# One-hot masks of the token lists: made in layer 2, two experts ahead, in place of layer 1, one expert ahead

**Profile.** How to read it: one execution, slowest core, us unless ns; L and a number is a source line. 1 busy time by engine, 2 the same in 40 slices (tenths; PEclk the granted TensorE clock), 3 DMA queues, 4 the chain that set the end, 5 groups by cost and what they waited for, 6 DMA issues and landing times.

```text
span 788.3 us, 13856 instructions
## 1 busy us (share of the span) xinstructions
PE 702.8 (89%) x4463; PEld 506.2 (64%) x4464; DVE 581.1 (74%) x1293; ACT 370.4 (47%) x715; POOL 402.3 (51%) x434
## 2 busy tenths in 40 slices
PE   4699999899989989621798999999999999999996
PEld 3344445445544533520578889798897988979896
DVE  4856887978887866678597694976949769497661
ACT  3357586677757667352152351523515235152430
POOL 1045485757656576222417538275382763727415
PEclk9689999999999999555699999999999999999999
DMA  8553455458243561300305525255252452524303
GB/s 220 137 136 92 106 166 126 112 144 221 80 119 91 145 214 29 113 0 0 107 1 127 94 89 69 65 124 96 86 70 63 121 98 84 72 64 121 47 9 45
DMA packets 58693, 76.88 MB, mean 98 GB/s; under 512 B 7168, under 2 KB 46080, under 8 KB 58624
## 3 DMA queue, kind: packets, MB, share of 16 engines
q1 hardware_dynamic: 46368, 59.64, 27.7%
q0 software_dynamic: 12288, 16.79, 12.6%
HBM read 38.12 MB, written 16.78 MB: 70 GB/s over the span
## 4 chain that ended last, share of the span: by engine, by line
PE 76%; DVE 13%; issue 4%; POOL 4%; ACT 1%; DMA 1%; SPq 0%; DVEq 0%; POOLq 0%; ACTq 0%
PE bank L1290 23%; PE bank L1274 23%; PE bank L983 5%; PE bank L1002 5%; PE bank L1020 3%; PE bank L1016 3%; PE bank L967 3%; PE bank L1025 3%; DVE copies L1624 2%; DVE maxes L1397 2%; PE bank L1253 2%; PE bank L1040 2%; PE bank L954 1%; DVE kst L1363 1%; POOL sq L1847 1%
## 5 line engine op out<-in xcount | busy, mean ns | idle before, releaser
L1290 PE MATMUL bank<-w2s,hid 128*128 128x256 f32 x1536 | 193.2, 285 | 6.5 <-issue 6.4
L1290 PEld LDWEIGHTS bank<-w2s,hid 128*128 128x128 f32 x1536 | 186.5, 192 | 9.8 <-issue 9.5
L1274 PE MATMUL bank<-xt,w1s 128*128 128x512 f32 x768 | 188.7, 400 | 1.5 <-DVE xt L1762 1.5
L1847 POOL TENSOR_TENSOR sq<-ex 128x512 f32<-128x512 f32 x128 | 140.3, 1112 | 88.6 <-ACT ex L719 88.1
L1274 PEld LDWEIGHTS bank<-xt,w1s 128*128 128x128 f32 x768 | 142.9, 190 | 33.0 <-issue 1.9
L899 ACT ACTIVATE hact<-bank,b1c 128x512 f32<-128x512 f32 x128 | 88.2, 689 | 113.4 <-DVE hid L1778 57.7
L1397 DVE TENSOR_REDUCE maxes<-bank 128x3 f32<-128x462 f32 (+1 forms) x192 | 102.1, 580 | 24.3 <-PE bank L983 23.8
L1932 POOL TENSOR_TENSOR carrier<-carrier 128x1 f32<-128x1 f32 x72 | 35.8, 498 | 160.0 <-DVE tok_next L1739 118.4
L1952 POOL DMA_INDIRECT out_dram<-y,tok_now x64 | 100.0, 1562 | 13.8 <-issue 11.2
L1778 DVE TENSOR_TENSOR hid<-hact,hid 128x512 fp32r<-128x512 f32 x128 | 94.6, 739 | 1.2
L719 ACT ACTIVATE ex<-bank 128x512 f32<-128x512 f32 x128 | 72.5, 591 | 28.9 <-PE bank L1002 28.5
(11 more groups left out here) (189 smaller groups left out, 889.5 us busy)
## 6 DMA issues: line engine op xcount, KB each, us to landing
qs<-qhi SPq DMA_DIRECT2D x64, 128.0 KB, 2.6
w1raw<-w_dram SPq DMA_DIRECT2D x8, 1024.0 KB, 8.2
w2raw<-w_dram SPq DMA_DIRECT2D x8, 1024.0 KB, 5.4
ks<-kst SPq DMA_DIRECT2D x96, 48.0 KB, 1.9
xc<-x_dram SPq DMA_DIRECT2D x8, 512.0 KB, 3.8
qs<-qlo SPq DMA_DIRECT2D x32, 128.0 KB, 2.5
xr<-x_dram SPq DMA_DIRECT2D x8, 512.0 KB, 5.2
out_dram<-x SPq DMA_DIRECT2D x8, 512.0 KB, 5.5
```

The lines of the kernel that those rows point to most:

```text
L1274: last = pe.matmul(HIDB[k % 4][:, :], w1s[a][:, at:at + P], xt[b][:, d, h * CT:(h + 1) * CT], start=(i == 0 and d == 0), stop=(i == 2 and ...
L1290: last = pe.matmul(YB[n % 2][:, 0:D], hid[a][:, m, n * P:(n + 1) * P], w2s[b][:, m * D:(m + 1) * D], start=(m == 0 and i == 0), stop=(m == ...
L1847: pool.tensor_tensor(sq[:, (quad % 2) * 4 + 2 * i + part, :], e, e, ALU.mult)\
```

**Starting point.**

| | us |
|---|---|
| median of 3 runs (790.71 to 792.57) | 792.56 |
| profiled execution, its own time | 790.17 |
| its span in the trace | 788.3 |
| TensorE matmuls busy | 702.8 (89%) |
| VectorE busy | 581.1 (74%) |
| GpSimd busy | 402.3 (51%) |
| ScalarE busy | 370.4 (47%) |

**Computes.**

```python
scores = softmax(xt @ Wr)                      # xt: 4096 x 256, Wr: 256 x 8
G, idx = top_k(scores.T, k)                    # k = 1024 tokens for each expert
X_in = xt[idx]                                 # 8 x 1024 x 256
h = gelu(einsum('ekd,edh->ekh', X_in, W1) + b1)    # layer 1: 256 -> 1024
X_e = einsum('ekh,ehd->ekd', h, W2) + b2           # layer 2: 1024 -> 256
out = zeros.at[idx].add(G * X_e)
x = x + out
```

**Modification.** The masks of expert e+2 are made in layer 2 of expert e: `hot_hi` in step 3, the four parts of `hot_lo` in steps 4 to 7. Expert 1's masks are made before the first expert, between the low halves of the first and of the second 512 tokens of expert 0. The hardware loop covers experts 1 to 5 in place of 1 to 6; expert 6 is written out, and makes no masks. The bodies of the other engines only take the new argument.

```diff
         def every_expert(tally, expert):
             tally.per_batch = per_expert
-            expert(0, True)
-            tally.loop(1, NE - 1, lambda e: expert(e, True))
-            expert(NE - 1, False)
+            expert(0, True, True)
+            tally.loop(1, NE - 2, lambda e: expert(e, True, True))
+            expert(NE - 2, True, False)
+            expert(NE - 1, False, False)
...
         # VectorE
-            def expert(e, has_next):
+            def expert(e, has_next, has_hot):
                 for k in range(2 * MT):
...
                     step(dve.tensor_copy(hid[0][:, m, cols], hact[:, k % 4, :]))
-                    if has_next and k == 0:
-                        high_slots(e + 1)
-                    if has_next and k < HOTS:
-                        hot_slots(e + 1, k)
                     if 4 <= k < 4 + PIECES:
                         low_w(k - 4, w2raw, w2s, w2hi_ready, w2lo_ready)
...
                     if has_next and 3 <= n < 7:
                         low_x(n - 3)
+                    if has_hot and n == 3:
+                        high_slots(e + 2)
+                    if has_hot and n >= ST - HOTS:
+                        hot_slots(e + 2, n - (ST - HOTS))
...
-            for g in range(4):
+            for g in range(2):
+                low_x(g, FIRST_TURNB[g])
+            high_slots(1)
+            for i in range(HOTS):
+                hot_slots(1, i)
+            for g in (2, 3):
                 low_x(g, FIRST_TURNB[g])
             every_expert(tally, expert)
```

**After the run.** The edit saved 1.0% of the run time.

The changed kernel takes 783.45 us, median of six runs (783.07 to 786.34); the kernel before took 791.71 us in six runs, the three of the table and three more. The medians differ by 8.26 us; the ratio of the runs is 0.9899, 95% interval 0.9877 to 0.9921: 1.0% faster. In 13 further runs, beside the experiments, the kernel before took 790.92 us; the ratios given there are to these. The profiled execution has a span of 780.7 us.

What follows compares the result with a forecast made beforehand. From expert 0 on TensorE was taken to set the end. The earlier 792.56 us less 6.4 us of gaps between layers 1 and 2 gave 786.2; the forecast was 786.4 us, range 784.0 to 789.5.

Steps and rivals of the forecast that it cites:

- all seven gaps: TensorE's stops between layer 1 and layer 2 of experts 0 to 6, 6.4 us together, predicted to close.
- layer 2 waits for the last low piece of `w2`: At the layer boundary TensorE waits for VectorE's last low half of w2, late behind the masks; expert 0's gap 2.21 us.
- over 4.9 us of VectorE leave layer 1: Four hot_lo of 1.22 us and one hot_hi leave layer 1, where the gaps want at most 2.21 us.
- some 3 us to spare: In layer 1, the margin claimed to remain though GpSimd's product may slow VectorE there as before.
- expert 1's masks, made ahead of expert 0, delay its first cast a little: Before expert 0: its second half of the tokens and first cast come a little later, less than the masks free.
- a mask of 1.22 us fits into each step of layer 2: In layer 2 VectorE waits 1.55 us for TensorE in a step, 1.45 for ScalarE before the next expert's first cast.
- The way to a slower kernel: Layer 2's masks meet GpSimd's scatters; six experts start over 1.5 us late, costing 9 us, near 795 us; chance of slower 0.04.
- 792.56 less 6.4: Whole-kernel sum: the earlier time less TensorE's idle time ahead of layer 2's matmuls gives 786.2 us.

**Why the forecast was right in its mechanism and too small in its size.**

The main cause: VectorE was late in layer 1, and TensorE stopped for it at each of the seven boundaries between layer 1 and layer 2 that follow masks. The move takes the masks out of layer 1, and TensorE's idle time ahead of layer 2's matmuls falls from 6.5 us to 0.0. With 2.2 us that the stops cost beyond their idle time (last point) this is the 8.66 us by which the stretch from layer 1 of expert 0 to layer 1 of expert 7 became shorter in the profiles.

- Forecast that all seven gaps, 6.4 us together, close: right. That it is VectorE's load and not the masks' place was shown by putting four unread comparisons of the same size into layer 1 of the changed kernel: the gaps came back, 10.4 us of idle time, 796.79 us. With two of them there were none, and the time was 784.86 us. In expert 1 the two made the last low piece of `w2` 2.1 us later and the four 4.5 us; 2.8 were to spare, and only what exceeds them cost.
- Forecast that layer 2 waits for the last low piece of `w2`: true of the kernel before, but only the first of two places where TensorE met a late VectorE. With that wait loosened and the masks left in layer 1 TensorE stopped two steps later, for the bank that VectorE's first bias add frees, and the time did not move (ratio 0.9999, 0.9986 to 1.0012).
- Forecast that over 4.9 us of VectorE leave layer 1, with some 3 us to spare while GpSimd's product slows VectorE as before: enough, but not as worked out. In expert 0 the last low piece came 5.5 us earlier in layer 1 and 3.3 us were to spare. In expert 1 it came only 3.1 us earlier, mainly as the meeting with GpSimd's products cost VectorE 3.4 us and not 2.1; that still closed a gap of 0.52 us.
- Forecast that expert 1's masks, made ahead of expert 0, delay its first cast a little: right. The cast came 8.0 us after the start of layer 1 in place of 7.0, and TensorE's layer 1 took 26.12 us in place of 26.17.
- Forecast that a mask of 1.22 us fits into each step of layer 2: right. 0.42 us of idle time are left in a step, and TensorE waits for none of it. The way to a slower kernel, masks that stretch against GpSimd's scatters and delay the next expert, did not come: the masks took 1.22 us there and the next layer 1 began without a gap.
- Forecast 786.4 us from a sum of 786.2; measured 783.45, just below the range of 784.0 to 789.5. The step that failed is the sum, "792.56 less 6.4". It priced a stop of TensorE at its idle time alone. A stop also costs a restart: behind one, the first 96 matmuls of layer 2 took 11.78 us, without one 11.51. The kernel before made eight (expert 0 had a second one of 0.04 us idle ahead of step 2), 2.2 us in all. With layer 2 of the changed kernel made to wait for all hidden values these matmuls took 11.75 to 11.79 us again in experts 0 to 5, so the restart comes with the stop and not with the masks. The trace of before had it to be read: the stretches of 11.78 us behind the gaps against four steps of 2.88. A smaller part of the miss is the kernel before itself, 791.71 us in six runs where the first three had 792.56; 791.71 less 6.5 and 2.2 is 783.0.

What the restart holds is seen in TensorE's timeline at the start of layer 2 in expert 1 (PEld is the loading of weights), first in the changed kernel, then in the kernel before:

```profile
462.45 0.39 PE L1275 MATMUL bank<-xt,w1s 128*128 128x512 f32 x1
462.68 0.28 PE L1291 MATMUL bank<-w2s,hid 128*128 128x256 f32 x1
...
465.17 0.19 PEld L1290 LDWEIGHTS bank<-w2s,hid 128*128 128x128 f32 x1 [0.96 <-issue]
465.18 0.38 PE L1290 MATMUL bank<-w2s,hid 128*128 128x256 f32 x1 [0.52 <-issue]
```

Without a stop the first matmul of layer 2 starts 0.16 us before layer 1's last one ends at 462.84, and takes 0.28 us; its weights were loaded from 462.45 on. Behind a stop nothing overlaps, and the first matmul takes 0.38 us, with its weights' load starting together with it. Lost overlap of 0.16 us and 0.10 us of a longer first matmul are the restart, within the rounding. The profile models the ends of matmuls; the sum does not hang on that, as from one expert to the next (2 to 3) the kernel before takes 49.33 us and the changed one 48.31, 1.02 apart, where the idle time was 0.74. The Trainium skill, "TensorE: Matmul & The Clock Gate", section "Single matmul latency", puts a single warm bf16 matmul at (398 + N) / 2.4 ns, of which 166 ns do not depend on N. The trace is near both, though these matmuls are fp32 pieces: 0.28 us for N = 256, where the formula gives an estimate of 0.27, and the overlap of 0.16 us.

**What to carry to other kernels.**

When a late engine stops TensorE, count the stops as well as their idle time: here each cost about 0.27 us more, a third on top of 6.5 us. Before loosening the wait at which it stops, look for the next wait on the same engine; taking the work away helped, loosening the first wait did not. Work moved off a busy stage pays only down to that stage's slack: here, in expert 1 of the changed kernel, 2.1 us more of VectorE time cost TensorE nothing, and of 4.5 us more only what lay over the spare 2.8.

**What the runs showed of the hardware.**

- One VectorE subtraction of 0.69 us took 4.07 when it met two GpSimd products that ran one behind the other; one comparison of 1.22 us took 4.72 in the same place. In the kernel before, where VectorE itself made the mask that let GpSimd start, two instructions, one of them a cast that reads a single tile, lost some 2.1 us together. So in expert 1 the move freed 3.1 us of layer 1 (the last low piece of `w2` came 20.76 us after the start of that layer 1, before 23.89), not the 4.9 us and more of the masks.
- A restart of TensorE cost 0.26 to 0.27 us behind 0.04 us of idle time (6.01 us for 48 matmuls in place of 5.75) as behind 2.4 us (11.77 for 96 in place of 11.50).
- Behind some stops the granted clock fell: 0.79 over the 14.37 us that followed 2.88 us of idle time, 0.80 over the 7.29 us that followed 2.51, and 0.87 over the 13.29 us that followed 1.89, a part of each at the 1.2 GHz level and not 2.4. Another stop of 2.51 us left the matmuls behind it at 11.75 us, at a granted clock of 1.00, as did the 2.21 us of the kernel before. So the length of the stop alone does not tell them apart; what does stays open.
